# Where two stages meet: the recurrence's weight loads and the wait for the last stores change places

### What does this kernel compute?

```python
B, H, W, D = 16, 48, 48, 96                      # 16 images of 2304 tokens, 96 channels
# stage 1, for each image: attention over its own tokens, an MLP, a norm over the image
x = x + (pos @ Wp + bp)
attn = softmax(x @ x.T);  out = relu(attn @ x @ W1 + b1) @ W2 + b2 + x
x2 = (out - mean(out)) * rsqrt(var(out) + 1e-5)
# stage 2: layer norm, in-projection, four GRUs over the 2304 tokens, gate, out-projection
xh = (x2 - mean_c(x2)) / sqrt(var_c(x2) + 1e-5)
x_inner, z = split((xh * ln_g + ln_b) @ w_in.T)
r, u, n = gates(x_inner_t @ wih.T + bih, h @ whh.T + bhh)   # each step needs h of the step before
h = (1 - u) * n + u * h
y = silu(sum of the GRUs) * silu(z) @ w_out.T;  result = x2 + y
```

### Which lines change?

`kept_full` (which held kept scores), `norm`, `xhT` and the semaphores that both stages use are allocated outside the attention stage and live until the recurrence ends. The raw weights become views into `kept_full`. SP issues their nine loads in the attention block, once the last matmul that reads `kept_full` is done and ahead of the last image's two stores. It no longer waits for those stores at the end of the attention block; it does so at the start of the recurrence's main block. The two preparation blocks have no loads left; they wait for all nine. `winT` and the column of `ln_b` are loaded once, where they were loaded twice. The preparation's arithmetic is the same.

```diff
+class Raw:
+    def __init__(self, flat):
+        self._flat, self._at = flat, 0
+        self.wh = self._take(D1, SLOTS * G3 * D).rearrange("p (i g) -> p i g", i=SLOTS)
+        self.wi = self._take(D, 2 * SLOTS * G3 * D).rearrange("p (k i g) -> p k i g", k=2, i=SLOTS)
 ...
+    def _take(self, rows, n):
+        self._at += n
+        return self._flat[0:rows, self._at - n:self._at]
@@ attention, SP @@
             store(B - 2)
+            sp.wait_ge(sem("values_done"), B * STEPS)
+            for dst, src in ((raw.wi, a["wih"]), (raw.wh, a["whh"]), (raw.bi, a["bih"]), (raw.win, a["win"]),
+                             (raw.winT, a["winT"]), (raw.wout, a["wout"]), (raw.g_row, a["ln_g"].to_broadcast([D, D])),
+                             (raw.g_col, a["ln_g"].rearrange("o c -> c o")),
+                             (raw.b_col, a["ln_b"].rearrange("o c -> c o"))):
+                sp.dma_start(dst, src).then_inc(shared("weights_in"), 16)
             store(B - 1)
-            sp.wait_ge(sem("x2_free"), 16 * (B + 1))
-            sp.wait_ge(sem("xh_free"), 16 * (B + 1))
@@ recurrence, SP @@
         def _(sp):
+            sp.wait_ge(shared("x2_free"), 16 * (B + 1))
+            sp.wait_ge(shared("xh_free"), 16 * (B + 1))
@@ gate_preparation @@
-        @block.sync
-        def _(sp):
-            for dst, src in ((winT_raw[:, :], a["winT"]), (wout_raw[:, :, :], a["wout"]),
-                             (g_col[:, :], a["ln_g"].rearrange("o c -> c o")),
-                             (b_col[:, :], a["ln_b"].rearrange("o c -> c o"))):
-                sp.dma_start(dst, src).then_inc(sem("gate_weights_in"), 16)
-            pe.wait_ge(sem("gate_weights_in"), 4 * 16)
+            pe.wait_ge(shared("weights_in"), 9 * 16)
@@ weight_preparation @@
-        @block.sync
-        def _(sp):
-            for dst, name in ((wh_raw, "whh"), (wi_raw, "wih"), (bi_raw, "bih"), (win_raw, "win"), (winT_raw, "winT")):
-                sp.dma_start(dst[:], a[name]).then_inc(sem("weights_in"), 16)
-            sp.dma_start(g_row[:, :], a["ln_g"].to_broadcast([D, D])).then_inc(sem("weights_in"), 16)
-            sp.dma_start(b_col[:, :], a["ln_b"].rearrange("o c -> c o")).then_inc(sem("weights_in"), 16)
-            pe.wait_ge(sem("weights_in"), 7 * 16)
+            pe.wait_ge(shared("weights_in"), 9 * 16)
@@ both stages @@
+def attention_stage(nc, a, x2_d, xh_d):
+    ctx = ExitStack()
+    shared = Sems(nc, ctx)
+    kept_full = ctx.enter_context(nc.sbuf_tensor("kept_full", [P, Plan().slots, BANK], F32))
+    norm = ctx.enter_context(nc.sbuf_tensor("norm", [P, NT, D], F32))
+    xhT = ctx.enter_context(nc.sbuf_tensor("xhT", [D, NI, 2, WIN], F16))
+    raw = Raw(kept_full[:, :, :].rearrange("p s n -> p (s n)"))
+    seams.append((ctx, shared, raw))
+    attention(nc, a, x2_d, xh_d, shared, kept_full, norm, xhT, raw)
```

More of the change, by code:

```diff
@@ L64 @@
 RU = WIN // RUN
+class Raw:
[3 more added lines that the diff above has]
+        self.wi = self._take(D, 2 * SLOTS * G3 * D).rearrange("p (k i g) -> p k i g", k=2, i=SLOTS)
+        self.bi = self._take(1, SLOTS * G3 * D).rearrange("p (i g) -> p i g", i=SLOTS)
+        self.win = self._take(D, 2 * D).rearrange("p (k d) -> p k d", k=2)
+        self.winT = self._take(D, 4 * D)
+        self.wout = self._take(D, 2 * D).rearrange("p (k d) -> p k d", k=2)
+        self.g_row = self._take(D, D)
+        self.g_col = self._take(D, 1)
+        self.b_col = self._take(D, 1)
+    def _take(self, rows, n):
+        self._at += n
+        return self._flat[0:rows, self._at - n:self._at]
 class Sems:
@@ L246, in images, with attention @@
         iteration(B - 1, None, i)
-def attention_stage(nc, a, x2_d, xh_d):
+def attention(nc, a, x2_d, xh_d, shared, kept_full, norm, xhT, raw):
     with ExitStack() as ctx:
@@ L290, in attention_stage @@
         v = sb("v", [P, NT, D2])
-        kept_full = sb("kept_full", [P, plan.slots, BANK])
         kept_half = sb("kept_half", [P, NT, BANK // 2])
@@ L307, in attention_stage @@
             sb(name, [P, NT + 1]) for name in ("var_eps", "lnv", "rsqrt0", "newton", "newton2", "newton3", "rstd"))
-        norm = sb("norm", [P, NT, D])
         xh_hi = sb("xh_hi", [P, XG, D], F16)
         xh_lo = sb("xh_lo", [P, XG, D], F16)
-        xhT = sb("xhT", [D, NI, 2, WIN], F16)
         grid_sb = kept_full[0:3, :, :].rearrange("p s n -> p (s n)")[:, 0:N]
@@ L346, in store @@
                 sp.wait_ge(sem("x2_done"), (b + 1) * XU)
-                sp.dma_start(x2o[b], norm[:, :, :]).then_inc(sem("x2_free"), 16)
+                sp.dma_start(x2o[b], norm[:, :, :]).then_inc(shared("x2_free"), 16)
                 sp.wait_ge(sem("xhT_done"), (b + 1) * XU)
                 sp.dma_start(xh_d[:, :, b, :].rearrange("w c t -> c w t"),
-                             xhT[:, :, :, :].rearrange("c w h t -> c w (h t)")).then_inc(sem("xh_free"), 16)
+                             xhT[:, :, :, :].rearrange("c w h t -> c w (h t)")).then_inc(shared("xh_free"), 16)
             load(0, 0)
@@ L512, in _ @@
         def _(dve):
-            dve.sem_inc(sem("x2_free"), 16)
-            dve.sem_inc(sem("xh_free"), 16)
+            dve.sem_inc(shared("x2_free"), 16)
+            dve.sem_inc(shared("xh_free"), 16)
             dve.wait_ge(sem("pos_ready"), 1)
@@ L638, in finish @@
                         if u == 0:
-                            dve.wait_ge(sem("x2_free"), (b + 1) * 16)
+                            dve.wait_ge(shared("x2_free"), (b + 1) * 16)
                         for m in t:
@@ L652, in finish @@
                         if u == 0:
-                            dve.wait_ge(sem("xh_free"), (b + 1) * 16)
+                            dve.wait_ge(shared("xh_free"), (b + 1) * 16)
                         for h in range(2):
@@ L856, in _, with recurrence @@
                 finish(B - 1, s, True)
-def recurrence_stage(nc, a, x2_d, xh_d, h_d, out):
+def recurrence(nc, a, x2_d, xh_d, h_d, out, shared, raw):
     with ExitStack() as ctx:
@@ L922, in recurrence_stage @@
         ps_y = ps_g[:, 0:RUN * D].rearrange("p (r d) -> p r d", r=RUN)
-        gate_preparation(nc, a, sem, wz_hi, wz_lo, wout, shift, shift_up, ps_g)
-        weight_preparation(nc, a, sem, wh_hi, wh_lo, wx_hi, wx_lo, ps_rz, ps_n[0][0][0:D, 0, 0:2, 0],
+        gate_preparation(nc, a, sem, shared, raw, wz_hi, wz_lo, wout, shift, shift_up, ps_g)
+        weight_preparation(nc, a, sem, shared, raw, wh_hi, wh_lo, wx_hi, wx_lo, ps_rz, ps_n[0][0][0:D, 0, 0:2, 0],
                            zeros=r + h_lo + h_hi + state + x_lo[0] + x_lo[1], ones_row=h_hi,
@@ L1292, in _, with gate_preparation @@
             walk(pe, iteration, drain)
-def gate_preparation(nc, a, sem, wz_hi, wz_lo, wout, shift, shift_up, ps_g):
+def gate_preparation(nc, a, sem, shared, raw, wz_hi, wz_lo, wout, shift, shift_up, ps_g):
     with ExitStack() as ctx:
@@ L1300, in sb @@
             return ctx.enter_context(nc.sbuf_tensor(name, shape, F32))
[L1302 to L1305, removed]
+        winT_raw, wout_raw, g_col, b_col = raw.winT, raw.wout, raw.g_col, raw.b_col
         wz_scaled = sb("wz_scaled", [D, 2, D])
         block = ctx.enter_context(nc.Block())
-        @block.sync
-        def _(sp):
-            for dst, src in ((winT_raw[:, :], a["winT"]), (wout_raw[:, :, :], a["wout"]),
-                             (g_col[:, :], a["ln_g"].rearrange("o c -> c o")),
-                             (b_col[:, :], a["ln_b"].rearrange("o c -> c o"))):
-                sp.dma_start(dst, src).then_inc(sem("gate_weights_in"), 16)
         @block.tensor
         def _(pe):
-            pe.wait_ge(sem("gate_weights_in"), 4 * 16)
+            pe.wait_ge(shared("weights_in"), 9 * 16)
             for k in range(2):
@@ L1324, in _ @@
         def _(dve):
-            dve.wait_ge(sem("gate_weights_in"), 4 * 16)
+            dve.wait_ge(shared("weights_in"), 9 * 16)
             flat = wz_scaled[:, :, :].rearrange("c k e -> c (k e)")
@@ L1337, in _, with weight_preparation @@
             dve.wait_ge(sem("gate_weights_done"), 4)
-def weight_preparation(nc, a, sem, wh_hi, wh_lo, wx_hi, wx_lo, ps_rz, shift, zeros, ones_row, ones):
+def weight_preparation(nc, a, sem, shared, raw, wh_hi, wh_lo, wx_hi, wx_lo, ps_rz, shift, zeros, ones_row, ones):
     with ExitStack() as ctx:
@@ L1345, in sb @@
             return ctx.enter_context(nc.sbuf_tensor(name, shape, dt))
[L1347 to L1353, removed]
+        wh_raw, wi_raw, bi_raw, win_raw, winT_raw = raw.wh, raw.wi, raw.bi, raw.win, raw.winT
+        g_row, b_col = raw.g_row, raw.b_col
         win_g = sb("win_g", [D, 2, D1])
@@ L1400, in _ @@
         def _(dve):
-            dve.wait_ge(sem("weights_in"), 7 * 16)
+            dve.wait_ge(shared("weights_in"), 9 * 16)
             for k in range(2):
@@ L1419, in _, with recurrence_stage @@
             dve.wait_ge(sem("lo_done"), pairs)
+seams = []
+def attention_stage(nc, a, x2_d, xh_d):
[7 more added lines that the diff above has]
```

(5 more changed lines are left out.)

### Where does the old version spend its time?

The page is one execution under the profiler, slowest core; times in us unless marked ns, Lnnn a source line. Parts: engine busy times, 40 slices in busy tenths (PEclk is TensorE's granted clock), DMA queues, the critical chain, the costliest instruction groups (busy, mean ns, idle before and its releaser), DMA issues.

```text
span 7734.9 us, 278365 instructions
## 1 busy us (share of the span) xinstructions
PE 6979.2 (90%) x108322; PEld 5489.4 (71%) x108322; DVE 5560.6 (72%) x19650; ACT 4293.2 (56%) x16020; POOL 175.3 (2%) x189
## 2 busy tenths in 40 slices
PE   8999999999999588888888888889999999999998
PEld 5655565556555477777777777778888888888887
DVE  5767776777677466666666666668888888888887
ACT  4555655565555255555555555555555555555555
POOL 1000000000000000000000000000000000000000
PEclk9999999999999555555555555555555555555555
DMA  1111111111111100000000000001111111111111
GB/s 24 19 23 19 26 26 23 19 26 26 23 19 18 28 16 17 16 17 16 17 16 17 16 17 16 17 23 57 53 56 55 54 56 55 56 55 56 55 56 54
DMA packets 481024, 244.85 MB, mean 32 GB/s; under 512 B 317407, under 2 KB 451423, under 8 KB 479169
## 3 DMA queue, kind: packets, MB, share of 16 engines
q1 hardware_dynamic: 480804, 242.66, 13.0%
HBM read 143.48 MB, written 99.09 MB: 31 GB/s over the span
## 4 chain that ended last, share of the span: by engine, by line
PE 43%; DVE 15%; ACT 5%; issue 3%; DMA 0%; ACTq 0%; DVEq 0%
PE ps_rz L1210 10%; PE ps_rz L1214 7%; PE ps_rz L1212 6%; DVE new L1120 5%; DVE h_hi L1122 5%; ACT z L1062 5%; DVE kept L1116 5%; PE ps_n L1210 4%; PE ps_g L1233 4%; PE ps_n L1212 3%; PE ps_n L1214 3%; PE ps_g L1252 2%; PE ps_n L1198 1%; PE ps_n L1199 1%; PE ps_n L1200 1%
## 5 line engine op out<-in xcount | busy, mean ns | idle before, releaser
L1210 PE MATMUL ps_rz<-h_hi,wh_hi 97*128 97x16 f16 x18432 | 1594.2, 177 | 576.0 <-DVE h_hi L1122 502.3
L1210 PEld LDWEIGHTS ps_rz<-h_hi,wh_hi 97*128 97x128 f16 x18432 | 1230.9, 104 | 1101.9 <-DVE h_hi L1122 1094.0
L1112 DVE TENSOR_TENSOR_SCAN ps_n<-r,ps_n 96x128 f32<-96x128 f32 x2304 | 978.3, 425 | 1033.4 <-ACT r L1059 1033.4
L1212 PE MATMUL ps_rz<-h_hi,wh_lo 97*128 97x16 f16 x18432 | 1540.1, 174 | 0.0
L1049 ACT ACTIVATE hist<-state 96x64 f32<-96x64 f32 x2304 | 735.5, 319 | 1060.1 <-DVE state L1124 1060.1
L1212 PEld LDWEIGHTS ps_rz<-h_hi,wh_lo 97*128 97x128 f16 x18432 | 1253.1, 106 | 0.0
L1214 PE MATMUL ps_rz<-h_lo,wh_hi 96*128 96x16 f16 x18432 | 1209.4, 176 | 0.0
L1210 PE MATMUL ps_n<-h_hi,wh_hi 97*128 97x16 f16 x9216 | 1085.9, 188 | 0.0
L1212 PE MATMUL ps_n<-h_hi,wh_lo 97*128 97x16 f16 x9216 | 1085.9, 188 | 0.0
L1059 ACT ACTIVATE r<-ps_rz 96x64 f32<-96x64 f32 x2304 | 520.9, 226 | 621.5 <-PE ps_rz L1214 621.5
L730 PE MATMUL ps_s<-x_lo,q_hi 96*128 96x512 f32 (+1 forms) x1440 | 856.6, 595 | 6.0 <-DVE x_lo L535 4.7
(11 more groups left out here) (157 smaller groups left out, 16968.5 us busy)
## 6 DMA issues: line engine op xcount, KB each, us to landing
state_scratch<-hist SPq DMA_DIRECT2D x288, 192.0 KB, 2.1
xw<-xhat_scratch SPq DMA_DIRECT2D x288, 96.0 KB, 1.9
h_fw<-state_scratch SPq DMA_DIRECT2D x144, 192.0 KB, 2.8
h_rv<-state_scratch SPq DMA_DIRECT2D x144, 192.0 KB, 2.7
xT<-in_xT SPq DMA_DIRECT2D x16, 864.0 KB, 17.0
x_raw<-in_x SPq DMA_DIRECT2D x16, 864.0 KB, 5.6
x_scratch<-norm SPq DMA_DIRECT2D x16, 864.0 KB, 5.1
xhat_scratch<-xhT SPq DMA_DIRECT2D x16, 864.0 KB, 16.4
```

The lines of the kernel that those rows point to most:

```text
L1112: dve.tensor_tensor_scan(out=pairs, data0=r[c][:, :, :].rearrange("d c e -> d (c e)"), data1=pairs, initial=0.0, op0=ALU.mult, op1=ALU.add ...
L1210: pe.matmul(out, wh_hi[:, w, :], h_hi[c][:, cols], start=False, stop=False, skip_group_check=True)
L1212: pe.matmul(out, wh_lo[:, w, :], h_hi[c][:, cols], start=False, stop=False, skip_group_check=True)
```

### How fast was the old version?

| what | value |
|---|---|
| time, median of three (lowest to highest) | 7725.85 us (7725.44 to 7727.73) |
| the profiled execution: its own time, its span | 7736.72 us, 7734.9 us |
| PE, DVE, ACT busy, share of the span | 90%, 72%, 56% |
| PEclk, slices 1 to 13 of 40 | 9 tenths or more |
| PEclk, slices 14 to 40 | 5 tenths |
| `r` activation of the GRU steps (L1059) | x2304, 226 ns each |
| store of `xhT`, issue to landing | 16.4 us |
| store of `norm`, issue to landing | 5.1 us |
| wait for the weights before L1320, before L1390 (PE) | 21.5 us, 26.1 us |

### Did it help?

New time over old: 0.9946, so faster.

| what | before | after |
|---|---|---|
| time, median (lowest to highest) | 7727.35 us (7725.44 to 7727.73), 5 executions | 7684.39 us (7682.26 to 7693.03), 5 executions |
| ratio after / before, 95% interval | | 0.9946 (0.9935 to 0.9957) |
| the profiled execution: its own time, its span | 7736.72 us, 7734.9 us | 7693.03 us, 7691.2 us |
| PE, DVE, ACT busy | 90%, 72%, 56% | 91%, 72%, 56% |
| last xhT store issued, recurrence's first load issued | 2547.18, 2611.21 us | 2545.73, 2566.76 us |

The kernel is 43.0 us faster (7727.35 - 7684.39), and the seam is 43.0 us shorter (64.03 - 21.03).

A forecast was written before the change was run, and what follows sets the result against it. The prediction took DMA latency to bound the seam. Removing three waits of 14.4, 3.3 and 25.3 us, 43.0 us in all, from 7727.35 us was to give 7683 us, between 7672 and 7696 us.

The forecast's parts named there:

- The store's landing: End of the attention block: it ends at the last xhT store's issue instead of its landing, 14.4 us gone.
- The loads: The two preparation blocks: waits for gate weights, 3.3 us, and for the second set of weights, 25.3 us, fall away.
- Added up as if independent: Seam between attention and recurrence: three waits of 14.4, 3.3 and 25.3 us go, summed to 43.0 us.
- In time: Attention's tail: loads issued after the last values at 2516.5 are there about 2543 us, 3.7 us ahead of costing anything.
- What stays: Weight preparation: gate preparation 1.2 us, win_g to wx_lo's end 16.5 us, and block ends of about 0.45 us each remain.
- GpSimd's clearing: Weight preparation: clearing the weights, 5.4 us, may hold VectorE 1 us in its first round; later PE-bound rounds absorb it.
- The rival, slower steps from new places in memory: Recurrence: moved tiles make steps 1% slower, costing 51 us, time 7734 us; chances within 0.2% 0.04, slower 0.03.
- the forecast's first statement: Seam between attention and recurrence: it is bound by DMA latency, all on the path from 2547.18 to 2611.21 us.

### Why was the prediction right in its sum, and where a step missed?

The change loads the recurrence's weights while the last image's tail still runs and no longer waits for the last two stores before the weights are prepared. Three waits at the seam of the stages went: 14.4 us of landing of the xhT store, 3.3 us for four gate weights, and 25.3 us for seven others, of which nothing is left but the ends of blocks. The forecast was their sum, 43.0 us, and a time of 7683 us. The time fell from 7727.35 to 7684.39 us, 43.0 us, and in the traces the stretch from the last store's issue to the recurrence's first load fell from 64.03 to 21.03 us. The main cause of the gain is that the nine loads and the landing of the last store no longer stand between the attention's last work and the preparation of the weights. It is shown by doing the parts one after another: the new places in memory alone bring the stretch to 61.48 us, the loads moved under the tail as well bring it to 33.74 us, and the wait for the stores moved as well brings it to 21.03 us. That forecast and measurement agree to a tenth is in part chance: the interval of the ratio allows a gain of 33 to 50 us, and against 26 later executions of the kernel before (median 7726.42 us) the gain is 42.0 us.

- **The store's landing.** It was said that the attention block would end with the issue of the last store, and that the recurrence's load would find the landing over. DVE began on the gate weights 2.4 us after that issue, and the store had landed 6.4 us before the recurrence's first load was issued, where 4.6 us were forecast. With the wait alone put back at the end of the attention block the kernel took 7696.69 us, 12.3 us more, and the same stretch 12.7 us more. It is 12.7 and not 14.4 us because the landing itself is quicker with the new places in memory (14.6 us from the issue's start, against 16.4).
- **The loads.** It was said that the two waits for weights, 28.6 us in all, would vanish. DVE's idle time before win_g, the first vector operation of the weight preparation, fell from 25.74 to 0.54 us. From the kernel with the new places in memory but all loads and waits as before (7724.87 us) to the kernel with the loads early and the store wait kept (7696.69 us) is 28.2 us, and 27.7 us in the stretch.
- **Added up as if independent.** The sum holds only with both halves. With the store wait moved and the loads left in the preparation blocks the kernel took 7721.94 us, 2.9 us less than with neither (7724.87 us): the first weight load, issued behind the xhT store, took 10.08 us to issue and landed 0.02 us after the store, and DVE began on the gate weights 15.4 us after the store's issue. The 12 us came only once the loads had gone out ahead of the store. The prediction did not see this; it did no harm since the change has both.
- **In time.** The loads were forecast to be there at about 2543 us, ahead of the stores by 3.7 us. They had landed by 2539 us, with 6 us to spare, having been issued from 2515.44 us.
- **What stays.** The arithmetic from win_g to the last wx_lo, the end of the weight preparation, was to stay at 16.5 us; it took 16.4. GpSimd's clearing was to hold VectorE 1 us in the first round, with later rounds absorbing it. The first wh_hi began 5.45 us after win_g where it had been 4.63, and the idle time ahead of the second round fell from 1.48 to 0.60 us.
- **The rival, slower steps from new places in memory.** With the places alone changed the kernel took 7724.87 us, ratio to before 0.9998 (0.9988 to 1.0007). From its first load on, the recurrence took 5125.0 us in that kernel and 5124.4 us in the changed one, against 5123.7 us before, so the steps were not slower. PEclk was 5 tenths throughout it in both the kernel before and the changed one, as forecast.

The step that missed is the forecast's first statement, that DMA latency bounds the seam. For the largest of the three waits it is a load's rate. The matrix whh has 97 rows, and its load ran on one DMA engine at 25 GB/s. With that load cut into 96 rows and one, and nothing else changed, the kernel before took 7710.20 us, 16.2 us less, and the wait before win_g was 9.06 instead of 25.74 us. The sum is untouched by this, since it took the wait's length from the trace. But more than a third of what the move brought, 16 of 43 us, could have been had by cutting one load in two, and with the loads under the tail that slow load has only spent the spare time. The changed kernel with whh in two pieces was not run; its loads were in 9 us before they were needed, so no gain is to be expected there.

### What carries over to other kernels?

A wait at a seam can be priced from the trace and its price added up, if what removes it really runs under something else. A load issued behind a large store in the same queue does not: moving the wait without moving the load was worth 3 us of 12. Whether a load issued from another engine's queue would fare better was not tried. Before a wait for a load is hidden, see what it is made of: a DMA share of 0.06 over many microseconds was one engine of 16 here, and cutting a 97-row load at row 96 took 16.7 of 25 us away.

### What did the runs show of the hardware that was not expected?

- An issue can take long without any wait of the program. The load of winT took 0.36 us to issue in the kernel before, and 10.08 us right behind the xhT store. In the changed kernel the load of bih, 4.5 KB, took 5.86 us behind those of wih and whh. The seven loads of which the 97-row load of whh is the first were issued over 12.1 us (2569.03 to 2581.17), and with whh in two pieces all eight over 3.8 us (2567.19 to 2571.00).
- The same store from another place in the core's on-chip memory landed sooner: xhT 14.6 against 16.4 us, norm 4.7 against 5.1 us, with the same bytes and the same destination. All four kernels with the new places show it; the kernel before with whh in two pieces, which kept the old places, shows 16.4 and 5.1 us. Why the place matters was not tried.
